# Two FFN openings with the first block of h quantised alone, x's third tile quantised in the attention, and bias parts made by rows

## The chip, the cores and the metric

One Trainium2 chip, 8 cores, one launch. Each core computes one batch row (1024 tokens of 256 features) with the same program and no exchange between cores. The metric is device time of the slowest core in microseconds. Engines: TensorE (PE), VectorE (DVE), ScalarE (ACT), GpSimd (POOL) and SyncE (SP), which only issues DMAs here. They run their own instruction streams and meet at semaphores.

## The reference

```python
x = x + gla(_layernorm(x))        # gated linear attention, 2 heads of 128, output gate, norm
x = x + ffn(_layernorm(x))        # FFN, the first time
x = x + attn(_layernorm(x))       # causal softmax attention, 16 heads of 16, rope, biases bq bk bv bo
x = x + ffn(_layernorm(x))        # FFN, the second time, same weights

def fp4_quant_dequant(x):         # blocks of 16 along the last dim
    scale = max(max|block| / 6, 1e-12);  xn = x / scale
    return nearest of {0, .5, 1, 1.5, 2, 3, 4, 6}(|xn|) * sign(xn) * scale
def fp4_linear(x, w):  return fp4_quant_dequant(x) @ fp4_quant_dequant(w).T
def ffn(x):            # w_gate, w_up: 704 x 256, w_down: 256 x 704
    h = silu(fp4_linear(x, w_gate)) * fp4_linear(x, w_up)
    return fp4_linear(h, w_down)
```

## The kernel before

A core's 1024 tokens are 8 tiles of 128 rows (one row a partition). x stays in SBUF from start to end. There are four phases in one program: the gated scan (`gla_phase`), FFN1 (`ffn_phase`, with the projections of the attention woven in), the attention (`attention_phase`), and FFN2 (`ffn_phase` again). Nothing is planned by a scheduler: each engine has its own `slot(t, p)`, called for t = -2, -1, 0, ..., and the order of the statements in it is the order of its queue. Each statement waits on the semaphores of its inputs.

**A tile of x in an FFN.** `Front.statistics` (VectorE: mean and variance), `deviation` (POOL: two small operations, and `minus_mean` a third), normalise (ScalarE, or VectorE in the phase before), then the `Quantiser`'s seven stages on VectorE, each waiting for the one before: `largest` (L87, a block maximum), `scales` (L94), `reciprocals` (L101), `below_ties` (L107), `divide` (L114), `powers` (L121) and `roundings` (L128). POOL then rounds with two operations over the whole tile (`round_all`, L135 and L138), and VectorE's `rescale` (L166) writes xq. TensorE turns xq through PSUM (L771), ScalarE copies it out (L638).

**A tile of h.** TensorE makes gate(t) and the two halves of up(t) (L675). ScalarE takes silu, VectorE multiplies (`gated`, L353), and h goes through the same seven stages, POOL's two and the rescale at 704 elements a partition instead of 256. TensorE turns hq (L760), ScalarE copies it (L631), TensorE makes the down product (L794), and VectorE adds it to x (L359).

**Slots.** In slot t VectorE does `gated(t)`, the stages of h(t) interleaved one by one with those of x(t+3), `add_down(t-2)` behind stage 1, statistics of x(t+4) and `H.rescale(t-1)` behind stage 2, and `X.rescale(t+2)` behind stage 3. TensorE does gate(t+1), the first half of up(t+1), turns h(t-1), turns x(t+2), makes the second half of up(t+1), then down(t-1). The second half of up(t+1) therefore stands behind the turning of x(t+2), and `gated(t+1)` waits for it. x tiles 0 and 1 are quantised in the phase before (`READY = 2`): in slots 8 and 9 of the scan for FFN1, in the last steps of the attention for FFN2. In the openings TensorE issues matmuls with unused results (`keep_streaming`, L248): 6 before x(2) is turned (`idle_before_x`), 11 before h(0) is turned (`idle_before_h`).

**The end of the scan.** VectorE's slot 8 ends with `split_bias`, which writes the attention's bias (3 rows of 768) as three bf16 parts, one a partition row, by computing all parts on all three rows and adding them up with 0/1 masks from the identity. Slot 9 then has the statistics of x(1) for FFN1, `gate_output(7)` (the scan's last output times its gate, L1171, with its statistics), x(1)'s normalise and stages. POOL makes the deviation, ScalarE normalises that output (L1498), TensorE turns it, ScalarE copies (L1579), TensorE multiplies by wo and adds x (L1817, L1818), ScalarE writes x (L1585, `output_added`). Nine groups of FFN weights are turned by TensorE (L1831) and copied by ScalarE (L1616) in slots 7 to 9, by `TURN_GROUPS`; group 8 is the last of slot 9. `IDLE_MATMULS` places unused matmuls there as well. The FFN starts when all of x is written, all groups are turned and xq(0) and xq(1) exist (`gla_over`).

**The end of the attention.** VectorE's queue: rescale of x(0) and x(1), `divide_half` of the last phase (L2254, L2256), four `add_output`.

## Time and profile before

| | |
|---|---|
| runs, median (lowest to highest) | 528.16 us (527.38 to 529.55), 3 runs |
| the profiled execution | 528.58 us, span of its slowest core (7) 526.8 us |
| spans of all cores | 523.2 to 526.8 us |
| busy, core 7 | PE 478.4 us (91%), DVE 407.8 (77%), ACT 260.6 (49%), POOL 265.8 (50%) |
| chain that ended last | PE 58%, DVE 25%, issue 7%, ACT 6%, POOL 4% |
| stretches, core 7 | scan to 163.4 us, FFN1 (openings 163.4 to 186.8) and projections to about 300, attention to 446.5, FFN2 from 446.7 |

Times are microseconds from the first instruction of the core; all rows below are of core 7. A row of a timeline has start, duration, engine, line, operation, what it writes and reads, the count, and, in brackets, how long the engine stood idle before it and what ended that. A duration recorded includes what the instruction spent waiting for a port after it was issued.

### The profile page before, as it was taken

The numbers are of one execution on the slowest core, as the hardware profiler recorded it, in microseconds if no ns is written. First come the engines' busy times: TensorE is split into PE (matmuls) and PEld (weight loads), VectorE is DVE, ScalarE is ACT, GpSimd is POOL, SyncE is SP. The second block draws the span as 40 slices with busy tenths as digits, with TensorE's granted clock in tenths as the row PEclk, the third lists the DMA queues.
The fourth block names the chain that finished last, engine by engine and source line by source line (L and its number), as shares of the span: only waits on it lengthen the run. The fifth ranks groups of instructions, "written<-read, shape, count | busy, mean of one in ns | idle before, by whom it ended". The sixth has DMA issues, their size and how long they took to land.

```text
span 526.8 us, 9421 instructions; the slowest of 8 cores (523.2 to 526.8 us)
## 1 busy us (share of the span) xinstructions
PE 478.4 (91%) x3286; PEld 324.7 (62%) x3286; DVE 407.8 (77%) x873; ACT 260.6 (49%) x596; POOL 265.8 (50%) x354
## 2 busy tenths in 40 slices
PE   3988888889998999998899799999999987999996
PEld 2877777778885766654666555444444325676664
DVE  0899998888675999875468989996768632799965
ACT  2545466665444313235567455666577783423221
POOL 3489999999734787757553004000000120587651
PEclk9999999999999999999899999999999999999999
DMA  7930000000003000000000000000000000000000
GB/s 196 295 84 2 1 1 1 3 0 2 1 1 80 2 0 1 0 0 2 1 0 2 1 3 2 2 2 1 1 2 2 2 1 1 0 12 10 21 10 31
DMA packets 8128, 10.31 MB, mean 20 GB/s; under 512 B 969, under 2 KB 7634, under 8 KB 8018
## 3 DMA queue, kind: packets, MB, share of 16 engines
q1 hardware_dynamic: 8082, 9.71, 6.9%
q8 instruction: 27, 0.44, 0.4%
q14 instruction: 19, 0.16, 0.1%
HBM read 8.60 MB, written 1.05 MB: 18 GB/s over the span
## 4 chain that ended last, share of the span: by engine, by line
PE 58%; DVE 25%; issue 7%; ACT 6%; POOL 4%; DMA 0%; DVEq 0%; ACTq 0%; POOLq 0%
PE ffn_shared_ps L794 7%; PE att_OT_ps L2408 6%; PE ffn_gate_ps L675 6%; PE att_ST L2391 6%; PE ffn_up_ps L675 5%; PE att_MX L1990 5%; DVE att_maxes L2231 3%; PE gla_z_ps L1783 2%; DVE gla_queries L1142 2%; PE ffn_gate_ps L693 2%; PE ffn_p_misc L703 1%; PE ffn_up_ps L703 1%; PE ffn_hT_ps L760 1%; PE gla_score_ps L1725 1%; DVE gla_att L1160 1%
## 5 line engine op out<-in xcount | busy, mean ns | idle before, releaser
L2345 ACT ACTIVATE att_PT<-att_ST 128x512 f32<-128x512 f32 (+3 forms) x192 | 83.1, 493 | 31.7 <-PE att_ST L2394 23.1
L2231 DVE TENSOR_REDUCE att_maxes<-att_MX 128x1 f32<-128x512 f32 (+3 forms) x141 | 83.5, 655 | 15.2 <-PE att_MX L1993 9.2
L206 POOL TENSOR_SCALAR front_rstd<-front_mv 128x1 f32<-128x1 f32 x16 | 7.2, 448 | 127.8 <-DVE front_mv L200 127.4
L2391 PE MATMUL att_ST<-att_QT,att_KT 128*128 128x512 bf16 (+3 forms) x192 | 60.7, 328 | 2.7 <-ACT att_PT L2345 2.1
L1990 PE MATMUL att_MX<-att_KT,att_QT 128*128 128x512 bf16 (+3 forms) x176 | 53.4, 331 | 1.0 <-DVE att_maxes L2231 0.6
L794 PE MATMUL ffn_shared_ps<-wdT,ffn_hqT 128*128 128x256 f32 x192 | 48.5, 394 | 1.4 <-ACT ffn_hqT L632 0.9
L1382 POOL TENSOR_TENSOR gla_keys<-gla_keys,gla_prod 128x256 f32<-128x256 f32 x55 | 42.3, 774 | 3.7 <-PE gla_score_ps L1726 2.6
L794 PEld LDWEIGHTS ffn_shared_ps<-wdT,ffn_hqT 128*128 128x128 f32 x192 | 33.8, 189 | 15.3 <-issue 6.4
L675 PE MATMUL ffn_up_ps<-wuT,ffn_xqT 128*128 128x352 f32 x128 | 43.1, 459 | 0.0
L675 PE MATMUL ffn_gate_ps<-wgT,ffn_xqT 128*128 128x352 f32 x128 | 41.7, 469 | 1.1 <-ACT ffn_xqT L638 1.1
L2408 PE MATMUL att_OT_ps<-att_PT,att_V 128*32 128x512 f32 (+3 forms) x384 | 41.0, 498 | 0.4 <-ACT att_PT L2345 0.4
L2391 PEld LDWEIGHTS att_ST<-att_QT,att_KT 128*128 128x128 bf16 x192 | 18.4, 97 | 34.8 <-ACT att_PT L2345 25.8
L615 ACT ACTIVATE ffn_silu<-ffn_gate_ps 128x704 f32<-128x704 f32 x16 | 12.1, 757 | 55.7 <-PE ffn_gate_ps L675 55.7
L135 POOL TENSOR_TENSOR ffn_h<-ffn_h,ffn_hmagic 128x704 f32<-128x704 f32 x15 | 25.1, 1674 | 27.9 <-DVE ffn_hmagic L128 27.9
L1142 DVE TENSOR_TENSOR gla_queries<-gla_queries,gla_prod 128x256 f32<-128x256 f32 x56 | 30.4, 544 | 6.8 <-PE gla_score_ps L1719 4.4
L1725 PE MATMUL gla_score_ps<-gla_queries,gla_keys 128*128 128x64 f32 x160 | 26.5, 285 | 8.0 <-DVE gla_att L1160 4.7
L675 PEld LDWEIGHTS ffn_gate_ps<-wgT,ffn_xqT 128*128 128x128 f32 x128 | 23.3, 190 | 15.5 <-issue 2.7
L1725 PEld LDWEIGHTS gla_score_ps<-gla_queries,gla_keys 128*128 128x128 f32 x160 | 23.1, 190 | 12.6 <-DVE gla_att L1160 9.2
L675 PEld LDWEIGHTS ffn_up_ps<-wuT,ffn_xqT 128*128 128x128 f32 x128 | 23.1, 190 | 10.1
L1990 PEld LDWEIGHTS att_MX<-att_KT,att_QT 128*128 128x128 bf16 x176 | 17.1, 97 | 18.4 <-DVE att_maxes L2231 12.2
L2394 PE MATMUL att_ST<-att_w_mask_k,ident_b 128*128 128x128 bf16 x128 | 27.6, 219 | 0.0
L1365 POOL TENSOR_TENSOR gla_prod<-gla_prod 128x128 f32<-128x128 f32 (+6 forms) x55 | 25.7, 467 | 1.2
(279 smaller groups left out, 1220.7 us busy)
## 6 DMA issues: line engine op xcount, KB each, us to landing
att_KT<-const_fills SPq DMA_DIRECT2D x1, 1024.0 KB, 12.4
att_QT<-const_fills SPq DMA_DIRECT2D x1, 1024.0 KB, 7.8
out<-x_all SPq DMA_DIRECT2D x8, 128.0 KB, 1.7
x_all<-x SPq DMA_DIRECT2D x1, 768.0 KB, 9.5
att_QT<-L_ffn_w_down SPq DMA_DIRECT2D x1, 704.0 KB, 11.7
att_QT<-L_ffn_w_gate SPq DMA_DIRECT2D x1, 640.0 KB, 7.3
att_QT<-L_ffn_w_up SPq DMA_DIRECT2D x1, 640.0 KB, 9.0
gla_mask<-const_level_masks SPq DMA_DIRECT2D x1, 448.0 KB, 11.0
```

The costliest lines, as they stand in the source:

```text
L675: last = nc.tensor.matmul(out[:, a, 0:HALF], xqT[:, p, k, :], wT[:, k, a * HALF:(a + 1) * HALF], start=k == 0, stop=k == KD - 1)
L794: last = nc.tensor.matmul(down_ps, hqT[0:rows, 1 - p, k, :], wdT[0:rows, k, :], start=k == 0, stop=k == HK - 1)
L1142: V.tensor_tensor(second, second, for_both(product_pairs(p, i - 1)[:, :, 0], L), ALU.mult).then_inc(done["qs%d" % i], 1)
L1365: G.tensor_tensor(products(p, i), pairs[:, :, 0], pairs[:, :, 1], ALU.mult).then_inc(done["prod%d" % i], 1)
L1382: G.tensor_tensor(first, first, for_both(product_pairs(p, i - 1)[:, :, 1], L), ALU.mult).then_inc(done["ks%d" % i], 1)
L1725: mm(out, cosines(keys, p)[:, s], halves(cosines(queries, p)[:, s], L)[:, :, 1, :], start=True, stop=False)
L1990: last = nc.tensor.matmul(out[:, n, :], attention["QT"][:, qh, h, at:at + P], attention["KT"][:, h, k_first:k_first + keys], start=True, s ...
L2231: VE.tensor_reduce(unit_maxima(maxes, u), unit_part(MX[:, u % UNIT_RING, :], u), AX.X, ALU.max).then_inc(done["unit_max"], 1)
L2345: A(PT[:, m % 2, hh, cs:QHALF], ST[:, (GROUP * m + hh) % SCORE_RING, cs:QHALF], ACT.Exp, scale=SCALE_B).then_inc(done["exp"], 1)
L2391: last = mm(ST[:, n % SCORE_RING, cs:QHALF], KT[:, h, kt * P:(kt + 1) * P], QT[:, qh, h, cs:QHALF], start=True, stop=not diag)
L2394: last = mm(ST[:, n % SCORE_RING, cs:cs + P], ident_b[:, :], w["mask_k"][:, :], start=False, stop=True)
L2408: last = mm(OT_ps[hh * 32:(hh + 1) * 32, cs:QHALF], V[:, kt, at:at + VCOLS], PT[:, m % 2, hh, cs:QHALF], start=kt == 0, stop=kt == HALF_TI ...
```

## The change

Six edits:

- A `Front` takes a number of ready tiles (`ring`), which is also the number of buffers of xq: 2 for FFN1, 3 for FFN2. In the attention, x(2) is taken through statistics, normalise, the seven stages and the rescale, after the rescales of tiles 0 and 1 and ahead of the last `divide_half`; POOL gets its deviation and rounding.
- In either FFN, VectorE's slot 0 takes the statistics of x(4) first, then `gated(0)` and the stages of h(0) without those of x(3); `X.rescale(2)` follows stage 1 where x(2) isn't ready (FFN1). In slot 1 the order is `gated(1)`, all stages of x(3), `H.rescale(0)`, and then the interleaved stages of h(1) and x(4), with `X.rescale(3)` behind the first pair.
- Idle matmuls: none before x(2) in FFN2 (6 remain in FFN1), 4 instead of 11 before h(0) in both, 5 instead of 12 at `(CHUNKS + 1, "output")`.
- The scan's turn group 8 is turned and copied in the middle of slot 9, behind groups 6 and 7, instead of at its end.
- The bias parts: ScalarE rounds the bias to bf16, VectorE computes on each row what is left (row 0 nothing subtracted, rows 1 and 2 the first part), ScalarE rounds this, VectorE writes the result. `round_bias(0)` stands in ScalarE's slot 8, `split_bias(0)` in VectorE's slot 8, `round_bias(1)` in ScalarE's slot 9 behind the copies of groups 6 to 8, and `split_bias(1)` behind VectorE's last slot.
- Slots begin at -2 in both FFNs, and TensorE reads xq by the ring.

```diff
--- before.py
+++ after.py
@@ -58,8 +58,8 @@
 class Quantised:
 
 
-    def __init__(self, name, made, n, data, scale, inv, magic, out):
-        self.name, self.made, self.n, self.data = name, made, n, data
+    def __init__(self, name, made, n, data, scale, inv, magic, out, ring=2):
+        self.name, self.made, self.n, self.data, self.ring = name, made, n, data, ring
         self.scale, self.inv, self.magic, self.out = scale, inv, magic, out
 
 
...
         q, p = self.q, j % 2
         dve.wait_ge(self.done[q.name + "_rounded"], j + 1)
-        if j >= 2:
-            dve.wait_ge(self.done[q.name + "_turned"], j - 1)
-        self.nc.vector.tensor_tensor(blocks(q.out[:, p, :]), blocks(q.data[:, p, :]),
+        if j >= q.ring:
+            dve.wait_ge(self.done[q.name + "_turned"], j - q.ring + 1)
+        self.nc.vector.tensor_tensor(blocks(q.out[:, j % q.ring, :]), blocks(q.data[:, p, :]),
                                      spread(q.scale[:, p, :], q.n), ALU.mult).then_inc(self.done[q.name + "q"], 1)
...
 class Front:
...
-    READY = 2
-
-    def __init__(self, nc, ctx, tag, mem, buffers):
+    def __init__(self, nc, ctx, tag, mem, buffers, ring=2):
+        self.READY = self.RING = ring
         self.nc, self.x, self.minus_half = nc, mem["x"], mem["minus_half"]
...
-            magic=buffers["magic"], out=buffers["xq"]))
+            magic=buffers["magic"], out=buffers["xq"], ring=ring))
...
-    idle_before_x = {0: 6}
-    idle_before_h = {1: 11} if attention else {1: 11, tiles: 3}
+    idle_before_x = {0: 6} if attention else {}
+    idle_before_h = {1: 4} if attention else {1: 4, tiles: 3}
...
             def slot(t, p):
                 if proj and t == 2:
                     dve.wait_ge(attention["cleared"], 1)
+                if t == 0:
+                    front.statistics(dve, 4)
+                    gated(t, p)
+                    for n in range(STAGES):
+                        H.stage(dve, n, t)
+                        if n == 1 and ahead(2):
+                            X.rescale(dve, 2)
+                    return
                 if there(t):
                     gated(t, p)
+                second = t == 1
+                if second:
+                    for n in range(STAGES):
+                        X.stage(dve, n, 3)
+                    H.rescale(dve, 0)
                 if in_parts(t):
                     H.rescale(dve, t - 1)
                 if in_parts(t - 1):
@@ -437,9 +449,9 @@
                         project_cosines(t - ROPE_LAG)
                     if proj and n == 5 and there(t - PARTS_LAG):
                         project_rest(t - PARTS_LAG)
-                    if n == 2 and there(t - 1) and not in_parts(t) and not in_parts(t - 1):
+                    if n == 2 and not second and there(t - 1) and not in_parts(t) and not in_parts(t - 1):
                         H.rescale(dve, t - 1)
-                    if n == 3 and ahead(t + 2):
+                    if n == (0 if second else 3) and ahead(t + 2):
                         X.rescale(dve, t + 2)
                     if proj and n == 4 and there(t - TURN_LAG):
                         project_normalise(t - TURN_LAG)
...
+            in_slots(slot, -2, last_slot)
...
-                        last = nc.tensor.transpose(xT_ps[:, k, :], xq[:, p, k * P:(k + 1) * P],
+                        last = nc.tensor.transpose(xT_ps[:, k, :], xq[:, (t + 2) % front.RING, k * P:(k + 1) * P],
...
-                (CHUNKS + 1, "output"): 12, (CHUNKS + 1, "out"): 3}
+                (CHUNKS + 1, "output"): 5, (CHUNKS + 1, "out"): 3}
...
 TURN_GROUPS = {FIRST_TURN_SLOT: ([], [0, 1]), FIRST_TURN_SLOT + 1: ([2, 3], [4, 5]),
-               FIRST_TURN_SLOT + 2: ([6, 7], [8])}
+               FIRST_TURN_SLOT + 2: ([6, 7, 8], [])}
...
-        bias_left = [q_scratch[:, 0:3 * D], f[0:3].rearrange("p a n -> p (a n)")]
-        bias_part = [q_scratch[:, 3 * D:5 * D].bitcast(BF16)[:, 0:3 * D],
-                     sig[0:3].rearrange("p a n -> p (a n)").bitcast(BF16)[:, 0:3 * D]]
-        bias_sum = delta[0:3].rearrange("p a n -> p (a n)")
+        q_scratch = q_start[0:3].rearrange("p a k n -> p (a k n)")
+        bias_rest, bias_rounded = q_scratch[:, 0:3 * D], q_scratch[:, 3 * D:5 * D].bitcast(BF16)[:, 0:3 * D]
+        past_first = f[0:3, 0, 0:1]
...
-            def split_bias():
+            def split_bias(part):
 
                 rows, to = loads["bias"], attention["w"]["bias"]
-                dve.wait_ge(*loads["att"])
-                V.tensor_copy(bias_part[0], rows[:]).then_inc(done["bias0"], 1)
-                dve.wait_ge(done["bias0"], 1)
-                V.tensor_tensor(bias_left[0], rows[:], bias_part[0],
-                                ALU.subtract).then_inc(done["bias_left0"], 1)
-                V.tensor_scalar(bias_sum, bias_part[0], ident[0:3, 0:1], None,
-                                ALU.mult).then_inc(done["bias_sum0"], 1)
-                dve.wait_ge(done["bias_left0"], 1)
-                V.tensor_copy(bias_part[1], bias_left[0]).then_inc(done["bias1"], 1)
-                dve.wait_ge(done["bias1"], 1)
-                V.tensor_tensor(bias_left[1], bias_left[0], bias_part[1],
-                                ALU.subtract).then_inc(done["bias_left1"], 1)
-                dve.wait_ge(done["bias_sum0"], 1)
-                V.scalar_tensor_tensor(bias_sum, bias_part[1], ident[0:3, 1:2], bias_sum, ALU.mult,
-                                       ALU.add).then_inc(done["bias_sum1"], 1)
-                dve.wait_ge(done["bias_left1"], 1)
-                dve.wait_ge(done["bias_sum1"], 1)
-                V.scalar_tensor_tensor(to[:], bias_left[1], ident[0:3, 2:3], bias_sum, ALU.mult, ALU.add)
+                if part == 0:
+                    dve.wait_ge(*loads["att"])
+                    V.tensor_tensor(past_first, ident[0:3, 1:2], ident[0:3, 2:3], ALU.add).then_inc(done["past_first"], 1)
+                    dve.wait_ge(done["past_first"], 1)
+                    dve.wait_ge(done["bias_rounded"], 1)
+                    V.scalar_tensor_tensor(bias_rest, bias_rounded, past_first, rows[:], ALU.mult,
+                                           ALU.subtract).then_inc(done["bias_rest"], 1)
+                else:
+                    dve.wait_ge(done["bias_rounded"], 2)
+                    V.scalar_tensor_tensor(to[:], bias_rounded, ident[0:3, 2:3], bias_rest, ALU.mult, ALU.subtract)
...
                 if t == tiles:
-                    split_bias()
+                    split_bias(0)
...
             in_slots(slot, -2, tiles + 2, DEEP)
+            split_bias(1)
...
+            def round_bias(part):
+
+                if part == 0:
+                    act.wait_ge(*loads["att"])
+                    act.wait_ge(done["diag"], tiles)
+                else:
+                    act.wait_ge(done["bias_rest"], 1)
+                A(bias_rounded, bias_rest if part else loads["bias"][:], ACT.Copy).then_inc(done["bias_rounded"], 1)
+
...
                 if t == FIRST_TURN_SLOT + 2:
                     for n in before:
                         weights_out(n)
+                    round_bias(1)
                 if nxt:
                     gates(t + 1, p_next)
                 if last and t - 2 >= 1 and hands_on(t - 2):
                     fade_state(t - 2, p_last)
+                if t == tiles:
+                    round_bias(0)
                 if nxt:
                     angles(t + 1, p_next)
...
-                for j in range(front.READY):
+                for j in range(2):
...
@@ -2289,8 +2305,13 @@
                         front.normalise(dve, j)
                     elif 2 <= n < 2 + STAGES:
                         front.x_rows.stage(dve, n - 2, j)
-            for j in range(front.READY):
+            for j in range(2):
                 front.x_rows.rescale(dve, j)
+            front.statistics(dve, 2)
+            front.normalise(dve, 2)
+            for n in range(STAGES):
+                front.x_rows.stage(dve, n, 2)
+            front.x_rows.rescale(dve, 2)
             divide_half(len(PHASES) - 1)
             for c in range(HALF_TILES, TILES_B):
...
-            for j in range(front.READY):
+            for j in range(2):
                 front.deviation(pool, j)
-            for j in range(front.READY):
+            for j in range(2):
                 front.x_rows.round_all(pool, j)
+            front.deviation(pool, 2)
+            front.x_rows.round_all(pool, 2)
...
-        front2 = Front(nc, ctx, "ffn2", mem, fronts)
+        front2 = Front(nc, ctx, "ffn2", mem, dict(fronts, xq=sb("front_xq3", [P, 3, D])), ring=3)
```

## Rows read from the trace of the kernel before

**Rows 1.** Chain that ended last, end of the scan: start, duration, what.

```profile
149.63 1.36 DVE gla_q_start L1184
...
154.49 1.01 DVE att_w_bias L1198
...
155.98 0.44 DVE gla_o L1171
...
158.29 0.27 POOL gla_oshift L1396
```

**Rows 2.** Timeline, TensorE, end of the scan.

```profile
153.62 0.22 PE L1754 MATMUL gla_bank<-gla_state_s,gla_queries 128*128 128x128 bf16 x1
```

**Rows 3.** Chain that ended last, FFN2: start, duration, what.

```profile
456.45 1.34 PE ffn_up_ps L248 x12
...
470.19 2.56 PE ffn_gate_ps L675 x8
...
478.88 2.56 PE ffn_gate_ps L675 x8
```

**Rows 4.** Timeline, VectorE, opening of FFN1, then of FFN2.

```profile
169.74 0.89 DVE L353 TENSOR_TENSOR ffn_h<-ffn_up_ps,ffn_silu 128x704 f32<-128x704 f32 x1 [0.95 <-PE ffn_up_ps L675]
...
176.03 0.89 DVE L353 TENSOR_TENSOR ffn_h<-ffn_up_ps,ffn_silu 128x704 f32<-128x704 f32 x1
...
184.47 0.88 DVE L353 TENSOR_TENSOR ffn_h<-ffn_up_ps,ffn_silu 128x704 f32<-128x704 f32 x1
...
453.01 0.89 DVE L353 TENSOR_TENSOR ffn_h<-ffn_up_ps,ffn_silu 128x704 f32<-128x704 f32 x1 [0.95 <-PE ffn_up_ps L675]
...
459.31 0.89 DVE L353 TENSOR_TENSOR ffn_h<-ffn_up_ps,ffn_silu 128x704 f32<-128x704 f32 x1
...
461.36 1.33 DVE L94 TENSOR_SCALAR ffn_hscale<-ffn_hscale 128x44 f32<-128x44 f32 x1
...
467.75 0.88 DVE L353 TENSOR_TENSOR ffn_h<-ffn_up_ps,ffn_silu 128x704 f32<-128x704 f32 x1
...
472.45 0.94 DVE L166 TENSOR_TENSOR ffn_hq<-ffn_h,ffn_hscale 128x704 f32<-128x704 f32 x1
...
476.23 0.88 DVE L353 TENSOR_TENSOR ffn_h<-ffn_up_ps,ffn_silu 128x704 f32<-128x704 f32 x1
```

**Rows 5.** Timeline, TensorE, turning of h(1) in FFN1, then in FFN2.

```profile
190.82 0.85 PE L760 MATMUL ffn_hT_ps<-ident,ffn_hq 128*128 128x128 f32 x6 [0.16 <-DVE ffn_hq L166]
...
473.77 0.82 PE L760 MATMUL ffn_hT_ps<-ident,ffn_hq 128*128 128x128 f32 x6
```

**Rows 6.** Timeline, ScalarE, end of the scan.

```profile
154.82 0.59 ACT L1616 ACTIVATE wdT<-gla_bank 128x512 f32<-128x512 f32 x1
...
162.98 0.37 ACT L1585 ACTIVATE x_all<-gla_bank 128x256 f32<-128x256 f32 x1
```

**Rows 7.** Timeline, VectorE, where one chain of stages runs alone.

```profile
157.49 0.42 DVE L87 TENSOR_REDUCE front_scale<-front_xn 128x16 f32<-128x256 f32 x1
...
159.44 0.29 DVE L128 TENSOR_SCALAR front_magic<-front_magic 128x256 f32<-128x256 f32 x1
...
506.61 0.89 DVE L114 TENSOR_TENSOR ffn_h<-ffn_h,ffn_hinv 128x704 f32<-128x704 f32 x1
...
508.10 0.53 DVE L128 TENSOR_SCALAR ffn_hmagic<-ffn_hmagic 128x704 f32<-128x704 f32 x1
```

**Rows 8.** Timeline, POOL, rounding of x(0) in the scan, of h(0) in FFN2.

```profile
150.26 1.32 POOL L138 TENSOR_TENSOR front_xn<-front_xn,front_magic 128x256 f32<-128x256 f32 x1
...
460.97 1.68 POOL L138 TENSOR_TENSOR ffn_h<-ffn_h,ffn_hmagic 128x704 f32<-128x704 f32 x1
```

**Rows 9.** Timeline, VectorE, end of the attention.

```profile
440.14 0.26 DVE L2254 RECIPROCAL att_recip<-att_misc 128x16 f32<-128x16 f32 x1 [9.29 <-PE att_misc L2417]
```

**Rows 10.** Stretches: bounds, length, busy time by engine (instructions), granted clock, DMA.

```profile
242.00:257.00 15.00, 10.74 (x74) 7.18 (x73) 10.30 (x17) 9.77 (x15) 11.71 (x12) 1.00 0.01 2
257.00:262.00 5.00, 5.00 (x28) 3.64 (x27) 1.69 (x2) 3.77 (x7) 0.85 (x1) 0.66 0.00 0
```

More of the change, by code:

```diff
@@ L477, in _ @@
             enter(dve)
-            in_slots(slot, front.READY - 4, last_slot)
+            in_slots(slot, -2, last_slot)
             in_slots(tail_slot, last_slot, tail_end)
@@ L549, in _ @@
             enter(pool)
-            in_slots(slot, front.READY - 4, last_slot)
+            in_slots(slot, -2, last_slot)
             in_slots(tail_slot, last_slot, tail_end)
@@ L666, in _ @@
             enter(act)
-            in_slots(slot, front.READY - 4, last_slot)
+            in_slots(slot, -2, last_slot)
             in_slots(tail_slot, last_slot, tail_end)
@@ L828, in _ @@
             enter(pe)
-            in_slots(slot, front.READY - 4, last_slot)
+            in_slots(slot, -2, last_slot)
             in_slots(tail_slot, last_slot, tail_end)
```

## The prediction

> **What bounds the kernel now.** I read the spans of the cores first, then the chain of waits by engine, then the stretches around the edits as timelines, engine by engine. The slowest core sets the time: core 7, 526.8 us; the profiled execution took 528.58 us, so 1.8 us lie outside the span, and it is 0.4 us above the median of 528.16. I add the sum of changes to the median. Three stretches matter.
>
> End of the gated scan: the chain runs through `split_bias`. From 149.06 to 155.50 VectorE does nothing else (its last six operations there from 149.63), and only then takes `gate_output(7)`, at 155.98, although TensorE had its input ready at 153.84; POOL's root, ScalarE's normalisation, two TensorE steps and the first FFN hang on it [rows 1, 2].
>
> Openings of the FFNs: the chain names TensorE there, and it holds idle matmuls (12 records in 1.34 us are 6 matmuls, 0.22 us each, so 2.45 us for 11) [rows 3]. That misleads: VectorE is dense from `gated(0)` to `gated(2)`, 14.7 us in either FFN, and its end is what slot 2 waits for. In FFN1 TensorE's transposes of h(1) wait 0.16 us for VectorE's `H.rescale(1)`; in FFN2 they start at 473.77 with hq(1) ready at 473.39, 0.38 us of slack [rows 4, 5]. So in slots 1 and 2 whatever delays VectorE delays the whole FFN; whatever TensorE is spared is worth nothing beyond that.
>
> **The change, part by part.**
>
> Bias parts. Seven operations of VectorE (6.4 us) become a tiny one and one scalar_tensor_tensor in slot 8 (1.0 us, as L1198 took [rows 1]), and one more behind the slots; ScalarE gets two roundings of 3x768. A ScalarE copy of 512 elements takes 0.59 us and one of 256 0.37, so 768 takes 0.8 [rows 6]. The first rounding stands in slot 8 where ScalarE later waits for over 2 us, hidden; the second stands in slot 9 ahead of `normalise_output(7)`. VectorE is then free at about 151.5 and `gate_output(7)` goes at 153.88, 2.1 us earlier. Its root is ready 2.6 us later (155.98 to 158.56 before), at 156.5. But ScalarE now has group 8 of the weights (TensorE 155.0 to 155.6, copies to 156.3), the rounding (157.1) and `output_added(6)` (157.3), whose product TensorE does behind group 8. The normalisation goes at about 157.25 instead of 158.59: 1.3 us. The 7 idle matmuls taken from `(9, "output")` free 1.55 us of TensorE (0.22 each [rows 3]) and keep it from being the last. At the tail, group 8's transposes (0.45) and copies (0.55) no longer stand between the last product and the last tile of x: another 1.0 us. x is complete at 161.0 instead of 163.36. VectorE has its second bias operation (1.0), two mask casts and `X.rescale(1)` before that, with POOL's rounding of tile 1 between; I get 161.15 for it. **Scan: −2.2 us.** Bounds: −1.3 if the removed group hides nothing, −2.7 if nothing new is met.
>
> FFN1's opening. x(2) is unchanged in time and the 6 idle matmuls remain, so `gated(1)` stays at 176.03. What two chains interleaved cost must be priced as chains alone: a dependent operation starts 0.04 us behind the end of the one before, an independent one 0.08 us ahead of it. x's chain alone takes 2.24 us (157.49 to 159.73); h's last three alone 2.0 us, all seven 3.84 with the small ones of x's size [rows 7]. h(0) is done at 174.73, and POOL rounds it from 174.81 to 178.24 (two of 1.67). VectorE idles until 176.03: 1.3 us. Then come `gated(1)`, x(3)'s largest (177.25), and its `scales`, which meets POOL: before, in the same place (461.36), this tiny operation took 1.33 us and ended 0.04 us behind POOL's second (460.97 + 1.68) [rows 4, 8]. Here it ends at 178.28; the rest of x(3) at 179.90; `H.rescale(0)` holds until 180.64; POOL's rounding of x(3), held up by it, ends at 182.16; `X.rescale(3)` goes at 182.24, with 0.46 us of VectorE idle in front. From there to `gated(2)` are 4.24 us (two scales, two reciprocals, statistics 0.5, two below-ties, two divides, four magic operations): 186.48 against 184.47. hq(0) comes 1.0 us earlier and serves nobody: TensorE turns it and waits for xq(3). **FFN1: +2.0 us**, for hT(1) had no slack and slots 2 and 3 are VectorE's. Queued behind the late VectorE are POOL's rounding of h(1), then `H.rescale(1)`, then TensorE's hT(1).
>
> FFN2's opening. x(2) comes from the attention; so the 6 idle matmuls go and `gated(1)` moves from 459.31 to 457.97. h(0) is done at 457.78; POOL 457.86 to 461.34. `scales` of x(3) asks at 459.23, between POOL's two operations: at 150.26 POOL's second was recorded 1.32 us long (0.73 alone), since a VectorE operation that had waited since 149.63 went first until 150.99, so a waiting VectorE wins the gap [rows 1, 8]. But `below_ties` then waits for the second, to 461.38. x(3) is done at 462.50, `H.rescale(0)` at 463.24, `X.rescale(3)` goes at 464.84, `gated(2)` at 469.08 against 467.75, +1.3 us; less 0.38 slack: **FFN2: +0.9 us**. By then TensorE's slots (470.19 to 478.88, 8.69 us [rows 3]) are longer than VectorE's (467.75 to 476.23, 8.48 us [rows 4]), so the rest of FFN2 just moves.
>
> What POOL blocks the rows show: `scales` at 461.36 ended with POOL's operation, while `gated(1)` at 459.31, one of whose inputs lies in PSUM, kept its 0.89 us although POOL was rounding from 459.22 on [rows 4, 8]. The Trainium skill (SBUF — State Buffer, "Who interferes with whom") says the same: a VectorE operation in a 2-port mode or with two SBUF inputs shares one port pair with GpSimd, "Whoever issues first gets the shared pair for the whole instruction". By that rule `scales` of x(3), issued ahead of POOL's second operation, goes first, as I assumed; the other way round FFN2 would be at +1.3.
>
> x(2) in the attention. 12 operations of VectorE and 5 of POOL, about 6.5 us with POOL's round trips. They cost nothing because VectorE sits idle 9.29 us ahead of the last `divide_half` at 440.14 [rows 9]; without that cover up to 6.5 us. POOL is idle there too.
>
> Bounds of the openings: if POOL never blocked x(3), FFN1 would be +0.5 and FFN2 −1.2; if VectorE loses every gap and POOL's root for x(5) is late as well, +2.3 and +1.4.
>
> **Sum:** −2.2 + 2.0 + 0.9 = +0.7, so 528.16 + 0.7 = 528.8 us.
>
> **Rivals.**
> A. The openings follow TensorE, as the chain of waits has it. Then FFN1 loses 7 idle matmuls (1.56 us), FFN2 13 (2.9), the scan 2.2: 528.2 − 6.7 = 521.5 us. For it: TensorE has no gap from 452.7 to 473. Against: FFN1's 0.16 us waits for hq in slots 2 and 3. Chance 0.13.
> B. POOL's port does not hold x(3) up (VectorE gets in between, or the chain overlaps): −2.2 + 0.5 − 1.2 = −2.9, 525.3 us. Chance 0.18.
> C. Slower: TensorE's clock falls. I expect new gaps of 1.3 and 1.9 us in FFN1 (before x(3), before hT(1)) and 1.1, 1.3 and 1.0 in FFN2. From 242 to 257 us TensorE was busy for only 10.74 of 15 us, and 5 us with a mean granted clock of 0.66, partly at the lower level (1.2 GHz), followed, which gave away 0.34 x 5 = 1.7 us [rows 10]. One such stretch gives 530.5, two 532.2 us. It decides if more than one opening is hit. Chance 0.12.
> D. The scan's gain does not arrive, because ScalarE's second rounding or VectorE's second bias operation is last: −0.9 instead of −2.2, 530.1 us. Chance 0.07.
> E. The forecast, 528.8 us, its own range 527.3 to 530.3. Chance 0.50.
>
> 0.5% (2.6 us) is about what this measurement tells from no change: below 525.5 or above 530.8. Faster: all of A, half of B: 0.22. Slower: half of C and the edges of D and E: 0.09. Same: 0.69. The range, 524.0 to 531.0, takes in B, D, E and half of C.
>
> **What would show it.** In the profile of after: `gate_output(7)` about 0.1 us behind its product and FFN1's first gate product 2.2 us earlier; in FFN1, `gated(2)` 16.7 us behind `gated(0)` (14.7 before) and TensorE waiting over 1 us for hq(1); in FFN2, 16.1 us for the same distance; `scales` or `below_ties` of x(3) stretched to over 1 us beside POOL; the attention's last `divide_half` not moved. I am wrong if gated(0) to gated(2) is at or under 14.7, if hT(1) doesn't wait, or if TensorE's granted clock falls in an opening.

## The result, and the profile after

The changed kernel takes 529.26 us (median of 20 runs) against 527.53 (20 runs of the kernel before on the same chip): a ratio of 1.0034, 95% interval 1.0020 to 1.0048, or 1.8 us slower. That is within the 0.5% taken for no change, and the forecast was +0.7. The profiled execution took 527.1 us on its slowest core, core 3; the spans of the eight lie between 524.3 and 527.1 us, with a mean granted clock of 0.993 to 0.997 on every one. Before, five cores showed 1.000. That difference is the first thing to see. In some executions of most of these kernels the cores of one die run 7 us or more longer at a granted clock of about 0.94 or less; the ratios leave these out, but for one execution of the changed kernel (535.37 us) and five of the six of experiment 6.

To compare like with like I measured, on each core, from one product `gate_ps` to a later one (g0 is the first tile's), since they are TensorE's fixed marks in both kernels. This table is worked out from the timelines of all cores:

```
us                          before                  after, clock held      after, clock fell
first g0 (mean of 8 cores)  163.9                   161.6 (all cores)
FFN1 g0 to g3 / g3 to g4    22.44 / 9.05            22.51 / 10.87          22.51 / 12.46
FFN1 g4 to g5               9.07                    9.07                   8.69
FFN1 g5 to FFN2 g0          240.7 to 242.7          240.7 to 241.8         240.6 to 241.7
FFN2 g0 to g3 / g3 to g4    22.44 / 8.69            21.8 / 10.3             23.5 / 8.69
FFN2 g4 to the end          48.0                    48.0                   48.0
```

The columns go by where the clock fell: in FFN1 and between the FFNs the cores 2, 3, 5, 6 and 7 against 0, 1 and 4; in FFN2's rows 0, 2, 5 and 7 against the rest. So the scan gave 2.2 us, FFN1 took 1.9 on three cores and 3.1 on five, FFN2 took 1.0 on all. The mean span rose by 1.5 us, and the pieces account for 1.4 of it: −2.24 + 1.9 + 5/8 of 1.2 + 1.0 = 1.4.

**End of the scan.** The timeline of the changed kernel, slowest core, VectorE (start, duration, what; in brackets the idle time ahead of it and what ended it):

```profile
148.84 1.53 DVE L1197 SCALAR_TENSOR_TENSOR gla_q_start<-gla_q_start,gla_f,bias_rows 3x768 f32<-3x768 bf16 x1
...
153.48 0.42 DVE L1182 TENSOR_TENSOR gla_o<-gla_bank,gla_gate 128x256 f32<-128x256 f32 x1 [2.56 <-PE gla_bank L1770]
...
157.41 1.48 DVE L1201 SCALAR_TENSOR_TENSOR att_w_bias<-gla_q_start,ident 3x768 bf16<-3x768 bf16 x1
...
159.78 0.42 DVE L166 TENSOR_TENSOR front_xq<-front_xn,front_scale 128x256 f32<-128x256 f32 x1 [0.62 <-POOL front_xn L138]
```

and ScalarE:

```profile
155.81 0.83 ACT L1623 ACTIVATE gla_q_start<-gla_q_start 3x768 bf16<-3x768 f32 x1
156.57 0.39 ACT L1589 ACTIVATE x_all<-gla_bank 128x256 f32<-128x256 f32 x1
156.85 0.59 ACT L1502 ACTIVATE gla_o<-gla_o,gla_oshift,gla_orstd 128x256 f32<-128x256 f32 x1
...
160.24 0.38 ACT L1589 ACTIVATE x_all<-gla_bank 128x256 f32<-128x256 f32 x1 [1.65 <-PE gla_bank L1834]
```

and POOL's first rounding operation of x(0) and of x(1):

```profile
148.83 0.73 POOL L135 TENSOR_TENSOR front_xn<-front_xn,front_magic 128x256 f32<-128x256 f32 x1 [2.82 <-DVE front_magic L128]
...
157.25 0.83 POOL L135 TENSOR_TENSOR front_xn<-front_xn,front_magic 128x256 f32<-128x256 f32 x1 [1.27 <-DVE front_magic L128]
```

`gate_output(7)` no longer follows `split_bias` [rows 1]: VectorE idles 2.56 us ahead of it and goes 0.04 us behind its product. The normalisation (L1502) starts at once behind ScalarE's rounding and `output_added(6)`, as worked out. The two bias operations of VectorE last 1.5 us each, not 1.0: each starts beside one of these two operations of POOL and ends 0.81 us behind its end (149.56 and 158.08). It costs nothing, since one lies in front of the idle time and the other ahead of a rounding of POOL that VectorE still waits for.

**FFN1's opening**, VectorE, then POOL, then TensorE:

```profile
167.02 0.89 DVE L352 TENSOR_TENSOR ffn_h<-ffn_up_ps,ffn_silu 128x704 f32<-128x704 f32 x1 [0.39 <-PE ffn_up_ps L687]
...
173.31 0.89 DVE L352 TENSOR_TENSOR ffn_h<-ffn_up_ps,ffn_silu 128x704 f32<-128x704 f32 x1 [1.31 <-PE ffn_up_ps L687]
174.12 0.41 DVE L87 TENSOR_REDUCE front_scale<-front_xn 128x16 f32<-128x256 f32 x1
174.56 0.98 DVE L94 TENSOR_SCALAR front_scale<-front_scale 128x16 f32<-128x16 f32 x1
...
179.38 0.43 DVE L166 TENSOR_TENSOR front_xq<-front_xn,front_scale 128x256 f32<-128x256 f32 x1 [0.31 <-POOL front_xn L138]
...
183.53 0.88 DVE L352 TENSOR_TENSOR ffn_h<-ffn_up_ps,ffn_silu 128x704 f32<-128x704 f32 x1
```

```profile
173.83 1.68 POOL L138 TENSOR_TENSOR ffn_h<-ffn_h,ffn_hmagic 128x704 f32<-128x704 f32 x1
177.23 1.31 POOL L135 TENSOR_TENSOR front_xn<-front_xn,front_magic 128x256 f32<-128x256 f32 x1 [1.72 <-DVE front_magic L128]
```

```profile
178.01 0.88 PE L772 MATMUL ffn_hT_ps<-ident,ffn_hq 128*128 128x128 f32 x6 [0.36 <-DVE ffn_hq L166]
179.86 0.44 PE L783 MATMUL ffn_shared_ps<-ident,front_xq 128*128 128x128 f32 x2 [0.98 <-DVE front_xq L166]
...
190.02 1.38 PE L772 MATMUL ffn_hT_ps<-ident,ffn_hq 128*128 128x128 f32 x6 [2.00 <-DVE ffn_hq L166]
...
191.61 2.33 PE L687 MATMUL ffn_up_ps<-wuT,ffn_xqT 128*128 128x352 f32 x4
```

From `gated(0)` to `gated(2)` are 16.51 us (14.73 before [rows 4]). `scales` of x(3), a 0.17 us operation, lasts 0.98 and ends 0.03 us behind POOL's second rounding of h(0). h(1)'s transposes, which waited 0.16 us before [rows 5], wait 2.00. The last two rows show the clock: six transposes in 1.38 us instead of 0.85, and four products in 2.33 where the same four take 1.35 at the full clock. The same stretch of core 3 and of core 0 (bounds, length, busy us of TensorE, its weight loads, VectorE, ScalarE, POOL with instructions, granted clock, DMA):

```profile
186.00:194.00 8.00, 6.00 (x21) 4.05 (x20) 6.68 (x19) 2.38 (x5) 5.92 (x7) 0.79 0.00 0
```

```profile
186.00:194.00 8.00, 6.01 (x28) 4.12 (x27) 7.86 (x22) 2.38 (x5) 5.86 (x8) 1.00 0.00 0
```

Both cores left TensorE idle for the same 2 us; on core 3 it came back at a mean granted clock of 0.79 (part of the stretch at 1.2 GHz, the rest at 2.4), on core 0 it did not fall.

**FFN2's opening**, VectorE, TensorE and POOL:

```profile
452.33 0.89 DVE L352 TENSOR_TENSOR ffn_h<-ffn_up_ps,ffn_silu 128x704 f32<-128x704 f32 x1 [5.13 <-PE ffn_up_ps L687]
...
457.29 0.89 DVE L352 TENSOR_TENSOR ffn_h<-ffn_up_ps,ffn_silu 128x704 f32<-128x704 f32 x1 [0.19 <-PE ffn_up_ps L687]
...
458.54 0.35 DVE L94 TENSOR_SCALAR front_scale<-front_scale 128x16 f32<-128x16 f32 x1
458.92 0.25 DVE L101 RECIPROCAL front_inv<-front_scale 128x16 f32<-128x16 f32 x1
459.21 1.43 DVE L107 TENSOR_SCALAR front_inv<-front_inv 128x16 f32<-128x16 f32 x1
...
468.13 0.88 DVE L352 TENSOR_TENSOR ffn_h<-ffn_up_ps,ffn_silu 128x704 f32<-128x704 f32 x1
```

```profile
462.61 0.88 PE L772 MATMUL ffn_hT_ps<-ident,ffn_hq 128*128 128x128 f32 x6 [0.99 <-DVE ffn_hq L166]
464.46 0.44 PE L783 MATMUL ffn_shared_ps<-ident,front_xq 128*128 128x128 f32 x2 [0.97 <-DVE front_xq L166]
...
474.06 0.85 PE L772 MATMUL ffn_hT_ps<-ident,ffn_hq 128*128 128x128 f32 x6 [1.44 <-DVE ffn_hq L166]
```

```profile
457.18 1.68 POOL L135 TENSOR_TENSOR ffn_h<-ffn_h,ffn_hmagic 128x704 f32<-128x704 f32 x1 [7.76 <-DVE ffn_hmagic L128]
458.94 1.67 POOL L138 TENSOR_TENSOR ffn_h<-ffn_h,ffn_hmagic 128x704 f32<-128x704 f32 x1
```

15.80 us from `gated(0)` to `gated(2)`, 14.74 before. `scales` got in between POOL's two operations (0.35 us), and `below_ties` then lasted 1.43. POOL was at its second operation from 458.94 to 460.61.

**The attention.** x(2)'s last operation ends at 436.49, and the last division still waits for TensorE:

```profile
436.06 0.43 DVE L166 TENSOR_TENSOR front_xq<-front_xn,front_scale 128x256 f32<-128x256 f32 x1 [1.64 <-POOL front_xn L138]
439.46 0.26 DVE L2270 RECIPROCAL att_recip<-att_misc 128x16 f32<-128x16 f32 x1 [2.98 <-PE att_misc L2440]
```

Idle time of VectorE there fell from 9.29 us [rows 9] to 2.98 without moving anything.

### The profile page after: what moved, and what is told of

Its sections match the earlier page's. It is cut to its first block, busy times and chain, and to the rows that moved or that the text cites. A ratio compares the mean times of both kernels' runs of the same rounds, so it can differ in the third digit from the quotient of the medians.

```text
span 527.1 us, 9307 instructions; the slowest of 8 cores (524.3 to 527.1 us)
## 1 busy us (share of the span) xinstructions
PE 473.5 (90%) x3232; PEld 319.2 (61%) x3232; DVE 406.4 (77%) x870; ACT 261.4 (50%) x597; POOL 264.9 (50%) x353
## 4 chain that ended last, share of the span: by engine, by line
PE 57%; DVE 24%; issue 7%; ACT 6%; POOL 5%; DMA 0%; DVEq 0%; ACTq 0%; POOLq 0%
PE ffn_shared_ps L806 7%; PE att_OT_ps L2431 6%; PE att_ST L2414 6%; PE ffn_gate_ps L687 5%; PE ffn_up_ps L687 5%; PE att_MX L2006 5%; DVE att_maxes L2247 3%; PE gla_z_ps L1799 2%; DVE gla_queries L1153 2%; PE ffn_gate_ps L705 2%; PE ffn_hT_ps L772 1%; PE ffn_p_misc L715 1%; PE ffn_up_ps L715 1%; PE gla_score_ps L1741 1%; DVE gla_att L1171 1%
## 5 line engine op out<-in xcount | busy, mean ns | idle before, releaser
L205 POOL TENSOR_SCALAR front_rstd<-front_mv 128x1 f32<-128x1 f32 x16 | 5.8, 364 | 113.4 <-DVE front_mv L199 112.9
## 6 DMA issues: line engine op xcount, KB each, us to landing
gla_mask<-const_level_masks SPq DMA_DIRECT2D x1, 448.0 KB, 10.9
```

## The experiments

The first four ran together on one chip, the last three on another; each ratio is to the kernel before on the same chip.

**1. The scan's part alone.** `ffn_phase`, `Front` and the attention as before; `split_bias` by parts, `round_bias`, the turn groups and the 5 idle matmuls as changed.

```diff
 # on the kernel before
-            def split_bias():
+            def split_bias(part):
...
+            def round_bias(part):
...
-                (CHUNKS + 1, "output"): 12, (CHUNKS + 1, "out"): 3}
+                (CHUNKS + 1, "output"): 5, (CHUNKS + 1, "out"): 3}
...
-               FIRST_TURN_SLOT + 2: ([6, 7], [8])}
+               FIRST_TURN_SLOT + 2: ([6, 7, 8], [])}
```

> Kernel before with the scan's part of the change alone (bias parts on ScalarE and VectorE by rows, turn group 8 in the middle of slot 9, 5 idle matmuls instead of 12). Theory L (VectorE late in the openings costs FFN1 1.9 us and FFN2 1.0 us, the scan gives back 2.3 us): FFN1's first gate product 2.3 us earlier than before, both openings as before (22.4 us from the first to the fourth gate product), total about 525.2 us against 527.5, ratio 0.9955. Rival S (the scan's gain is eaten later by the start it collides with, or there is a fixed date behind it): the total moves by under 0.5 us, ratio above 0.999.

Measured: 525.45 us, ratio 0.9958 (0.9942 to 0.9974), −2.2 us. The mean of the first g0 is 161.6, 2.3 us earlier, and every stretch behind it is that of the kernel before (22.44, 9.05, 9.07; 22.43, 8.69), with clocks of 1.000 on six of eight cores. The scan's gain reaches the end of the kernel whole.

**2. The openings' part alone.** The changed kernel with the scan of the kernel before: experiment 1's edit, the other way round.

> Kernel of after with the scan as before (seven bias operations on VectorE, group 8 last, 12 idle matmuls): only the openings and x(2) in the attention are changed. Theory L: plus 1.9 in FFN1, plus 1.0 in FFN2, and 1.2 us more on the cores whose clock falls in FFN1's gap: 530.4 to 531.6 us against 527.5, ratio 1.0055 to 1.008. gated(0) to gated(2) 16.5 us in FFN1 and 15.8 us in FFN2 as in after. Rival C (the order costs nothing by itself, all of it is the lower clock): same distance but a ratio of about 1.0035 and no core without a fall slower than before.

Measured: 531.86 us, ratio 1.0075 (1.0059 to 1.0091), +4.0 us. `gated(0)` to `gated(2)` took 16.49 us in FFN1 and 15.80 in FFN2, as in the changed kernel. On six cores FFN1's opening kept its clock (22.50 + 10.87), on two it lost it (12.46). So the order costs by itself: on the six cores without a fall FFN1's opening took 1.9 us more than before. With experiment 1 the parts add up: −2.2 + 4.0 = +1.8. Not all of the 4.0 us lies in the openings: the slowest core of this profile kept its clock in both and lost 3.2 us between the FFNs (243.96 us from g5 to FFN2's g0), where its clock fell twice.

**3. No idle matmuls ahead of x(2) in FFN1.** `gated(1)` is then free to go earlier, as in FFN2.

```diff
-    idle_before_x = {0: 6} if attention else {}
+    idle_before_x = {}
```

> Kernel of after without the 6 idle matmuls ahead of x(2) in FFN1, which held gated(1) back while VectorE stood idle 1.31 us. Theory P (the lateness is POOL's port and the chain of x(3) behind it): gated(1) comes 1.3 us earlier, but then scales or below_ties of x(3) waits for POOL's second operation until the same moment as before, so gated(0) to gated(2) only shrinks from 16.5 to 16.1 to 16.3 us, and the total by 0.2 to 0.4 us against after. Rival I (it is VectorE's idle time): the whole 1.3 us arrives, 15.2 us from gated(0) to gated(2), total 1.3 us under after.

Measured: 529.08 us, ratio 1.0020 (1.0007 to 1.0032). VectorE on the slowest core:

```profile
167.35 0.89 DVE L352 TENSOR_TENSOR ffn_h<-ffn_up_ps,ffn_silu 128x704 f32<-128x704 f32 x1 [0.39 <-PE ffn_up_ps L687]
...
172.31 0.89 DVE L352 TENSOR_TENSOR ffn_h<-ffn_up_ps,ffn_silu 128x704 f32<-128x704 f32 x1
...
173.56 0.57 DVE L94 TENSOR_SCALAR front_scale<-front_scale 128x16 f32<-128x16 f32 x1
...
174.45 1.44 DVE L107 TENSOR_SCALAR front_inv<-front_inv 128x16 f32<-128x16 f32 x1
...
183.37 0.88 DVE L352 TENSOR_TENSOR ffn_h<-ffn_up_ps,ffn_silu 128x704 f32<-128x704 f32 x1
```

`gated(1)` comes 4.96 us behind `gated(0)` instead of 6.29, but `gated(2)` only 0.5 us earlier, at 16.02: x(3) meets POOL sooner, and the 1.33 us gained go mostly into its `below_ties` (1.44 us). POOL's rounding of h(0), not the idle 1.31 us, holds this order, and the distance came out just under the 16.1 to 16.3 expected.

This run also shows a fall of the clock that costs nothing. On cores 5, 0 and 7 it came in FFN1 from 178.3, 179.7 and 180.2 us on, about when x(3) is turned, and g0 to g3 took 23.5 to 23.7 us; but g3 to g4 then took 9.2 to 9.4, together 32.9 us as on the five other cores (22.0 + 10.9), because the wait for hq(1) shrank from 2.00 us to 0.3 to 0.5.

**4. The order of the kernel before, with all the rest of the change.** x(3) is quantised interleaved with h(0) again, and x(4) with h(1). The scan's part, x(2) in the attention and the early statistics of x(4) stay. The idle matmuls differ from the changed kernel in two places: the 11 ahead of h(0) come back, and the 6 ahead of x(2) in FFN1 go.

```diff
 # on the changed kernel
-    idle_before_x = {0: 6} if attention else {}
-    idle_before_h = {1: 4} if attention else {1: 4, tiles: 3}
+    idle_before_x = {}
+    idle_before_h = {1: 11} if attention else {1: 11, tiles: 3}
...
-                    gated(t, p)
-                    for n in range(STAGES):
-                        H.stage(dve, n, t)
-                        if n == 1 and ahead(2):
-                            X.rescale(dve, 2)
-                    return
...
-                second = t == 1
-                if second:
-                    for n in range(STAGES):
-                        X.stage(dve, n, 3)
-                    H.rescale(dve, 0)
...
-                    if n == 2 and ahead(t + 4):
+                    if n == 2 and ahead(t + 4) and t != 0:
...
-                    if n == 2 and not second and there(t - 1) and not in_parts(t) and not in_parts(t - 1):
+                    if n == 2 and there(t - 1) and not in_parts(t) and not in_parts(t - 1):
...
-                    if n == (0 if second else 3) and ahead(t + 2):
+                    if n == (1 if t == 0 else 3) and ahead(t + 2):
```

> Kernel of after with the stages of h(0) and x(3) interleaved again in slot 0 and h(1) and x(4) in slot 1, as before, but with the rest of the change kept (scan's part, x(2) in the attention for FFN2, statistics of x(4) first in slot 0), no idle matmuls ahead of x(2) and 11 ahead of h(0). Theory L: the order alone costs; gated(0) to gated(2) is 14.2 us in FFN1 (14.7 less the statistics) and 13.85 us in FFN2 (less x(2)'s rescale too), so minus 2.3 for the scan, minus 0.5 and minus 0.9: 523.8 us against 527.5, ratio 0.993, faster than before and after. Rival A (the cost is x(2) in the attention or the three buffers of xq): FFN2 stays 1 us slower than before, total about 526 us.

Measured: 523.90 us, ratio 0.9933 (0.9915 to 0.9951): 3.5 us faster than the kernel before and 5.3 faster than the changed one. VectorE in FFN1, slowest core:

```profile
169.54 0.89 DVE L352 TENSOR_TENSOR ffn_h<-ffn_up_ps,ffn_silu 128x704 f32<-128x704 f32 x1 [0.39 <-PE ffn_up_ps L676]
...
175.23 0.88 DVE L352 TENSOR_TENSOR ffn_h<-ffn_up_ps,ffn_silu 128x704 f32<-128x704 f32 x1
...
183.72 0.88 DVE L352 TENSOR_TENSOR ffn_h<-ffn_up_ps,ffn_silu 128x704 f32<-128x704 f32 x1
```

14.18 us there and 13.87 in FFN2; h(1)'s transposes wait 0.20 us and not at all. g0 to g3 takes 21.86 and 21.55 us, g3 to g4 9.07 and 8.69. So what costs is the order: the chains of h(0) and x(3) one behind the other instead of interleaved, with the places of the rescales that go with it, which no run separates. With the idle matmuls of each order the two kernels differ by 1.8 + 3.5 = 5.3 us. The closer neighbour is experiment 3, which has no idle matmuls ahead of x(2) either: against it `gated(0)` to `gated(2)` is shorter by 1.8 us in FFN1 and 1.9 in FFN2, and how many idle matmuls stand ahead of h(0) changes neither distance (experiment 7).

Where these 1.9 us lie can be worked out from VectorE's timelines of FFN2. From `gated(0)` to `gated(2)` both kernels do the same 34 operations, and their durations add up to 16.2 us in either, waits for POOL included. Interleaved, it is `scales` and `rescale` of h that POOL stretches (slowest core):

```profile
457.68 1.40 DVE L94 TENSOR_SCALAR ffn_hscale<-ffn_hscale 128x44 f32<-128x44 f32 x1
...
460.07 1.22 DVE L166 TENSOR_TENSOR ffn_hq<-ffn_h,ffn_hscale 128x704 f32<-128x704 f32 x1
```

What differs is how the operations follow each other. Interleaved, 31 of them start before the one ahead has ended, mostly by 0.08 us, which saves 2.3 us in sum. In the changed kernel only 18 do, and 14 stand behind one that they depend on and start 0.03 or 0.04 us behind its end; that saves 0.9 us. Another 0.5 us is idle time. So 1.4 us of the 1.9 is lost overlap, 0.5 is waiting, and POOL's port makes no difference. In FFN1, against the changed kernel, overlap accounts for 1.3 us and idle time for 1.6, and the operations themselves last 0.6 us less: 2.3 in sum.

**5. The new gaps filled.** The changed kernel, with idle matmuls put where TensorE waited, as many as fit.

```diff
-    idle_before_x = {0: 6} if attention else {}
-    idle_before_h = {1: 4} if attention else {1: 4, tiles: 3}
+    idle_before_x = {0: 6, 1: 4} if attention else {1: 4}
+    idle_before_h = {1: 4, 2: 8} if attention else {1: 7, 2: 5, tiles: 3}
```

> Only the idle matmuls of the changed kernel are altered: each of TensorE's new gaps in the two openings gets as many as fit into it at 0.24 us each (FFN1: four ahead of xT(3), eight ahead of hT(1), where 0.98 and 2.00 us were idle; FFN2: three more ahead of hT(0), four ahead of xT(3), five ahead of hT(1), where 0.99, 0.97 and 1.44 us were idle). VectorE's work is untouched. Theory K, the 1.2 us by which FFN1's opening is longer on five cores than on three is what the fall of TensorE's clock costs, and the fall follows the gaps: gated(0) to gated(2) stays at 16.5 and 15.8 us, no core shows the fall in FFN1, gates 0 to 4 take 22.5 + 10.9 us on all of them, and the kernel is about 1.2 us faster than the changed one, a ratio near 1.001 to the kernel before. Rival N, the fall has another cause, such as the power that all eight cores draw together: some cores still take 12.5 us from gate 3 to gate 4, and the ratio stays at 1.003. Rival F, an idle matmul delays the transposes behind it: over 1.0035.

Measured: 529.33 us beside 528.75 for the kernel before, ratio 1.0016 (1.0003 to 1.0029). TensorE, core 3:

```profile
188.56 1.95 PE L247 MATMUL ffn_hT_ps<-ident 128*128 128x128 f32 x16
190.63 0.87 PE L772 MATMUL ffn_hT_ps<-ident,ffn_hq 128*128 128x128 f32 x6
...
191.56 1.35 PE L687 MATMUL ffn_up_ps<-wuT,ffn_xqT 128*128 128x352 f32 x4
```

The same stretch, core 3, columns as above:

```profile
186.00:194.00 8.00, 7.88 (x44) 6.00 (x43) 7.90 (x22) 2.37 (x5) 5.85 (x8) 1.00 0.00 0
```

FFN1's opening takes 22.5 + 10.81 + 9.12 us on all eight cores, none at 12.46, with the granted clock at 1.00. VectorE's distance is unchanged (16.50). So the fall follows the gaps, and theory K holds. Experiment 6 ran on the same chip with the gaps left, and there FFN1's opening shows the fall on cores 0, 2, 3 and 6. Over all profiles, one execution of eight cores each: with the gaps (the changed kernel, experiments 2, 3 and 6) the clock fell in 14 of 32 openings of FFN1 and in 11 of 32 of FFN2; without them (the kernel before, experiments 1, 4, 5 and 7: waits of up to 0.6 us, and in experiment 7 a single longer one in each opening) in none of 80. By the stretches it stands 0.7 us above the kernel before, −2.1 in the scan (first g0 161.7 in the mean), +1.9 and +0.9 in the openings: what the changed kernel costs without its clock. The time says 0.8.

**6. Third tile of x back in FFN2's opening.**

```diff
-            front.statistics(dve, 2)
-            front.normalise(dve, 2)
-            for n in range(STAGES):
-                front.x_rows.stage(dve, n, 2)
-            front.x_rows.rescale(dve, 2)
...
-            front.deviation(pool, 2)
-            front.x_rows.round_all(pool, 2)
...
-        front2 = Front(nc, ctx, "ffn2", mem, dict(fronts, xq=sb("front_xq3", [P, 3, D])), ring=3)
+        front2 = Front(nc, ctx, "ffn2", mem, fronts)
```

> The changed kernel, but the third tile of x for FFN2 is quantised in FFN2's own opening again and not in the attention; x's fourth tile stays behind the second product. Theory R, the work in the attention is hidden there and FFN2's opening gains what FFN1's lacks: FFN2's gated(0) to gated(2) becomes 16.0 us as in FFN1 without the idle matmuls, against 15.8 in the changed kernel, so the part is worth 0.2 to 0.7 us and the ratio to the kernel before is 1.0038 to 1.0047. Rival M, the third tile in the attention costs time at its end (the last division, the output projection, FFN2's first slot come later): FFN1's last gate product to FFN2's first gets shorter by 0.5 us or more, and the ratio is under 1.003.

The ratio that came out, 1.0146 (1.0095 to 1.0197), can't be read, for the reason given with the result. The shortest execution took 530.56 us. Stage by stage, on the six cores of the profile whose mean granted clock is 0.989 or more, FFN2's opening takes 22.0 + 10.3 (or 23.7 + 8.69) us against 21.8 + 10.3 (23.5 + 8.69): 0.2 us, and 16.00 from `gated(0)` to `gated(2)` against 15.80. From g5 of FFN1 to g0 of FFN2 the time is the same with and without the extra tile (240.6 to 241.8). So theory R holds by the stages, at its lower end, and rival M falls; the total stays open.

**7. Interleaved, six idle matmuls instead of eleven.**

```diff
 # on experiment 4
-    idle_before_h = {1: 11} if attention else {1: 11, tiles: 3}
+    idle_before_h = {1: 6} if attention else {1: 6, tiles: 3}
```

> The interleaved kernel (the order of the kernel before, with the scan's and the attention's parts of the change), but six idle matmuls ahead of hT(0) in place of eleven, in both FFNs. There hT(0) waited 0.55 and 0.23 us for VectorE's hq(0) behind eleven of them. Theory V, VectorE sets the opening, so the 1.2 us that TensorE is spared is worth nothing: gated(0) to gated(2) stays at 14.2 and 13.9 us, TensorE waits 1.7 and 1.4 us for hq(0), and the time is that of the interleaved kernel, ratio 0.9925 to 0.994. Rival T, TensorE sets the opening: 0.5 to 1.2 us faster than the interleaved kernel, ratio 0.991 to 0.9925. Rival K2, the longer gap ahead of hT(0) lets the clock fall, and an opening takes about 1.2 us longer on the cores where it does: ratio 0.9955.

Measured: 524.67 us, ratio 0.9938 (0.9919 to 0.9957), with 14.19 and 13.85 us from `gated(0)` to `gated(2)`. TensorE, core 3, waits for hq(0) by the time it was spared:

```profile
178.97 0.88 PE L761 MATMUL ffn_hT_ps<-ident,ffn_hq 128*128 128x128 f32 x6 [1.66 <-DVE ffn_hq L166]
...
188.12 0.84 PE L761 MATMUL ffn_hT_ps<-ident,ffn_hq 128*128 128x128 f32 x6 [0.19 <-DVE ffn_hq L166]
```

The stretches of both openings are those of experiment 4 (21.86 and 9.07, 21.54 and 8.69; one core 21.72). VectorE sets the opening, and this gap of 1.66 us did not cost the clock in either opening of any core.

## Why the prediction was right, and where it was not

*Right in kind and range, 1.1 us low in its value.* The forecast of +0.7 lies below the measured interval (+1.1 to +2.5 us). Its sum is 528.9, not 528.8, when added up. Step by step:

- **Scan, −2.2.** Measured −2.2 by the mean of the first g0, −2.3 and −2.2 in experiment 1. On core 7, whose rows the working used, the chain came 0.2 us ahead of the times worked out (normalisation 157.25, seen 157.00; x complete 161.0, seen 160.78), and `X.rescale(1)` ended at 160.36 instead of 161.15. One term was mis-sized and hidden: VectorE's 3x768 operation was priced at 1.0 us by L1198 [rows 1] and takes 1.5 twice here, because the working left out that POOL rounds x(0) and x(1) beside it. Rival D falls.
- **FFN1, +2.0.** 16.5 us against 16.7, hT(1) waiting 2.00 us, +1.9 where the clock held. VectorE's wait ahead of `X.rescale(3)` was 0.31 and not 0.46.
- **FFN2, +0.9.** 15.8 us against 16.1, +1.0. `scales` won the gap and `below_ties` lost to POOL, as worked out (1.43 us). Of the rule that the prediction cites from the Trainium skill (SBUF — State Buffer, "Who interferes with whom"), that whoever issues first has the port for the whole instruction, the trace shows both sides: `scales`, asked for ahead of POOL's second operation, took 0.35 us, and `below_ties`, asked for behind its start, took 1.43. Rival B falls.
- **Chains alone against interleaved.** That a dependent operation starts 0.04 us behind the one before and an independent one 0.08 us ahead of it, the prediction worked in as a detail beside POOL's port. By experiment 4 it is the larger part: 1.4 of the 1.9 us between the two orders in FFN2, where POOL's port costs the same in both. What FFN1 would be if POOL never blocked x(3) (+0.5 in the prediction) was not tried.
- **x(2) in the attention, free.** Shown by the wait of 2.98 us that remains, and by experiment 6.
- **TensorE as the bound, rival A.** Falls twice: the changed kernel had fewer idle matmuls and was slower, and experiment 7 took five away from experiment 4's kernel in each FFN for nothing.
- **TensorE's clock, rival C.** This is the step that failed. The sum put it at nothing; it stood apart as an alternative with a chance of 0.12, and the text named "if TensorE's granted clock falls in an opening" as what would make it wrong. The clock did fall, in FFN1's opening on five of eight cores and in FFN2's on four. I had priced one fall at 1.7 us from the stretch of [rows 10]; in FFN1 it costs 1.6 us at once (12.46 against 10.87), of which the next slot returns 0.38, since TensorE then runs back to back at 8.69 us where it used to wait for VectorE: 1.2 net. In FFN2 it costs less than 0.1 us.

Why next to nothing in FFN2, the rows of core 0 show, where it fell earlier, right behind xq(3):

```profile
461.65 0.44 PE L783 MATMUL ffn_shared_ps<-ident,front_xq 128*128 128x128 f32 x2 [0.98 <-DVE front_xq L166]
461.92 2.36 PE L687 MATMUL ffn_up_ps<-wuT,ffn_xqT 128*128 128x352 f32 x4
464.07 3.67 PE L806 MATMUL ffn_shared_ps<-wdT,ffn_hqT 128*128 128x256 f32 x12
...
471.33 0.82 PE L772 MATMUL ffn_hT_ps<-ident,ffn_hq 128*128 128x128 f32 x6
```

The products are 1.0 and 0.7 us longer, and the 1.44 us that core 3 waits for hq(1) are gone: the slow stretch lies ahead of TensorE's next wait for VectorE, and is paid out of it. In the changed kernel's FFN1 it lies behind that wait, and nothing is left to pay it from. Experiment 3 shows that it is the place that counts and not the FFN: there the fall came ahead of the wait in FFN1 too, and cost nothing.

With the clock the account closes: +0.7 as forecast, which is what experiment 5 shows with no fall in either opening (0.7 by its stretches, 0.8 by its ratio); and 1.2 more on five of eight cores, of which the slowest decides: the measured +1.8. The changed kernel's slowest core is one of those five. The two ratios alone would not show this, as their intervals overlap (1.0003 to 1.0029, 1.0020 to 1.0048); the stretches of the eight cores do. What stays open is why the clock falls on some cores and not on others after the same wait (2.00 us on core 3, 1.99 on core 0), and why in FFN2 it is a different set of cores. The slowest cores, before and after, also carry one or two more us between the FFNs (241.7 to 242.7 against 240.7), where a clock fall like that of [rows 10] shows on one to four cores of every kernel here; its part in the time of a slowest core is not the change's.

## What to carry to other kernels

Two quantising chains of one engine cost less interleaved than one behind the other: here 1.8 and 1.9 us less in the two openings. The reason to look for first is not the port that another engine holds, which stretched the operations as much in either order in FFN2, but that in a chain alone each operation depends on the one before and can't start early, and that the engine idles where the chain waits. Before an order is changed to spare an engine, show that the engine ends last: idle matmuls on the chain of waits were cover, not work, and taking those ahead of h(0) away gave nothing (experiment 7); only those that held `gated(1)` back were worth 0.5 us (experiment 3). And a stall moved onto TensorE has two prices, the wait and perhaps the clock behind it; the second counts only where no wait follows that could absorb it, and idle matmuls that fit the gap take it away for nothing.

## What the runs showed of the hardware that was not expected

- A fall of TensorE's clock is not settled by the gap alone: with equal waits it came on five cores of eight in FFN1 (after waits of 0.36, 0.98 and 2.00 us), and not after a single one of 1.66 us on any core (experiment 7).
- It can cost next to nothing: with a stretch at the lower level in FFN2 g0 to g4 took 32.2 us, without it 32.1; in FFN1 of experiment 3 it took 32.9 us either way.
- VectorE's scalar_tensor_tensor on 3x768 elements takes 1.53 and 1.48 us here and took 1.00 and 1.01 in the kernel before. The types and the buffers are not needed to explain it: each of the longer two ends 0.81 us behind an operation of POOL that it started beside, as L1184 of the kernel before did (1.36 us [rows 1], POOL's operation ended at 150.18), and L1194 there, with a bf16 and an f32 source like L1197 here, ran while POOL stood idle. The two rows of the kernel before:

```profile
149.22 0.96 POOL L135 TENSOR_TENSOR front_xn<-front_xn,front_magic 128x256 f32<-128x256 f32 x1 [2.83 <-DVE front_magic L128]
```

```profile
153.38 1.00 DVE L1194 SCALAR_TENSOR_TENSOR gla_delta<-gla_sig,ident,gla_delta 3x768 f32<-3x768 bf16 x1
```
